# Adding up groups of weight rows with W as the moving operand, and a last unit in four parts with the large store issued later

## The chip, the cores and the metric

The kernel runs on one core of one Trainium2 chip. The metric is the device time of one execution in microseconds; of several executions the median is taken.

## The reference

Eight inputs matter: `x` (32 x 64 x 1024, so 2048 tokens), 32 weight corrections `wq` (32 x 1024 x 1024, int32, 128 MiB), their scales, a zero point for each, a bias correction, and a base weight and bias.

```python
dW = jnp.einsum('i,ijk->jk', scale * wscale, wq.astype(f32)) + jnp.dot(scale, wzp.astype(f32))
W = weight + dW
db = jnp.einsum('i,ij->j', scale * bscale, bq.astype(f32)) + jnp.dot(scale, bzp.astype(f32))
b = bias + db
out = x + jnp.einsum('bsi,oi->bso', x, W) + b
```

Everything is fp32 or int32. The residual `x` is added by putting ones on the diagonal of W.

## The kernel before, in words

The 1024 output rows of W are worked off in 16 units of 64 rows (`UNITS`, `H`). For each unit the 32 corrections come from HBM in 8 tiles of 1 MiB (`NF`). In a tile, partition `4c + a` holds two neighbouring output rows (`r` = 0, 1) of correction group `a`, 2048 int32 in all. The tiles go through a ring of 5 buffers (`RING`); SyncE (SP) issues the load of tile t when VectorE has taken tile t - 5 (L129 to L133). Behind the tiles of a unit comes the base weight of the next one (`stage`, L137), to whose diagonal GpSimd adds ones.

VectorE (DVE) makes one instruction per tile (L212): tile times coefficient plus the running sum, 128 partitions x 2048, into `W[:, u % 2, :]`. After 8 of them each W row still lies spread over 4 partitions, the groups. TensorE (PE) adds those up and turns W at the same time, `turn_w` (L243 to L254): 16 matmuls with a 128 x 128 piece of W as the loaded operand and the 128 x 32 matrix `fold` as the moving one, into the PSUM tensor `turn`. ScalarE (ACT) takes the outcome to SBUF as `WT`, with the zero-point sum added (`take_w`, L312). Then PE makes the product of the unit: 2 banks (`PAIRS`) x 8 pieces of the inner dimension x 2 halves, 32 matmuls with 64 columns loaded and 512 moving (L276). The two halves `h` write PSUM partitions 0 to 63 and 64 to 127. ACT takes each bank to `yT` and adds the bias (`take_product`, L321), PE turns it back with four 128 x 128 transposes (`turn_back`, L259), and ACT writes it to `y` (`take_result`, L326). In the last unit these last copies are VectorE's (L218).

The orders are written out by hand, one instruction stream for each engine with semaphores between them. Between the products of units u and u + 1 PE makes turn_back(u, 0), turn_w(u + 1), turn_back(u, 1). In the last unit turn_back(15, 0) stands in the middle of the second bank's product (L272). SP's last transfers are one store of 7 MiB (L142), for the first 14 units, and two of 512 KiB (L145) for the last two units' columns:

```python
sp.wait_ge(banks_free, (UNITS - 2) * PAIRS)
sp.dma_start(out_rows[:, :, 0:(NB - 1) * P], y[:, :, 0:(NB - 1) * P]).then_inc(stored, 16)
for b in range(PAIRS):
    sp.wait_ge(banks_free, (UNITS - 1) * PAIRS + b + 1)
    sp.dma_start(out_rows[:, 2 * b * QT:2 * (b + 1) * QT, (NB - 1) * P:],
                 y[:, 2 * b * QT:2 * (b + 1) * QT, (NB - 1) * P:]).then_inc(stored, 16)
```

The prologue turns x: 128 transposes (L229), 16 copies (L305), and makes the bias with 32 one-column matmuls (L237).

Of the kernel before, what the change touches and what calls it, by code (L numbers as in the profile page):

```python
# [8 lines left out]
F32 = mybir.dt.float32  # L9
# [11 lines left out]
def cond_linear_residual(nc: bass.Bass, x, scale, wq, wscale, bq, bscale, zp, weight, bias, out):  # L21
# [20 lines left out]
    with ctx:  # L42
# [9 lines left out]
        stage = sb("stage", [P, SLOT])  # L52
        WT = sb("WT", [P, 2, KT, H])
# [20 lines left out]
        turn = ctx.enter_context(nc.psum_tensor("turn", [P, 2, KT * P], F32))  # L74
# [19 lines left out]
        summed = sem("summed")  # L94
        w_turned = sem("w_turned")
# [12 lines left out]

        def y_bank(u, b):

            return y[:, 2 * b * QT:2 * (b + 1) * QT, u * H:(u + 1) * H].rearrange("p (h t) o -> p t h o", h=2)
# [4 lines left out]
        def as_bank(u, b):  # L116
            return acc[:, bank(u, b), :].rearrange("p (t h o) -> p t h o", h=2, o=H)

# [3 lines left out]
        @block.sync  # L122
        def _(sp):
            for i in range(TT // X_TILE):
                sp.dma_start(y[:, i * X_TILE:(i + 1) * X_TILE, :], x_rows[:, i * X_TILE:(i + 1) * X_TILE, :]  # L125
                             ).then_inc(x_loaded[i], 16)
            for t in range(UNITS * NF):
                u, i = t // NF, t % NF
                if t >= RING:  # L129
                    sp.wait_ge(summed, t - RING + 1)  # L130
                sp.dma_start(ring[:, t % RING, :],  # L131
                             wq[i:N:NF, u * H:(u + 1) * H, :].rearrange("a (c r) k -> c a (r k)", r=2)
                             ).then_inc(tile_loaded[t % RING], 16)  # L133
# [13 lines left out]
            sp.wait_ge(stored, 16 * (1 + PAIRS))  # L147
# [22 lines left out]
        def _(dve):  # L170
# [45 lines left out]
            for b in range(PAIRS):  # L216
                dve.wait_ge(y_turned, (UNITS - 1) * PAIRS + b + 1)
                nc.vector.tensor_copy(y_bank(UNITS - 1, b), as_bank(UNITS - 1, b)).then_inc(banks_free, 1)  # L218

        @block.tensor  # L220
        def _(pe):
            pe.wait_ge(ident_ready, 1)
            for t in range(TT):
# [4 lines left out]
                for k in range(KT):  # L228
                    mm = nc.tensor.transpose(turn[:, t % 2, k * P:(k + 1) * P],  # L229
                                             y[:, t, k * P:(k + 1) * P], ident[:, :])  # L230
# [12 lines left out]
            def turn_w(u):  # L243
# [18 lines left out]

            turn_w(0)
            pe.wait_ge(b_taken, 1)
            for u in range(UNITS):

                pe.wait_ge(WT_ready, u + 1)
                for b in range(PAIRS):
                    if u >= 2:
                        pe.wait_ge(banks_free, (u - 2) * PAIRS + b + 1)  # L270
                    for k in range(KT):
                        if u == UNITS - 1 and b == 1 and k == 2:  # L272
                            turn_back(u, 0)
# [5 lines left out]
                if u + 1 < UNITS:  # L279
                    turn_back(u, 0)  # L280
                    turn_w(u + 1)
                turn_back(u, 1)

        @block.scalar
        def _(act):
# [17 lines left out]
            for t in range(TT):  # L303
                act.wait_ge(x_turned, t + 1)
                nc.scalar.copy(xT[:, :, t * P:(t + 1) * P],  # L305
                               turn[:, t % 2, :].rearrange("k (j p) -> k j p", p=P)).then_inc(xT_ready, 1)
# [20 lines left out]

            take_w(0)
            for u in range(UNITS):
                take_product(u, 0)  # L330
                take_product(u, 1)
                if u + 1 < UNITS:
                    take_result(u, 0)
                    take_w(u + 1)
                    take_result(u, 1)
# [27 lines left out]
```

## Time and profile before

| | us |
|---|---|
| median of 3 runs | 389.85 (389.16 to 390.18) |
| the profiled execution | 387.96 |
| its span, first to last instruction | 385.9 |
| outside the span | 2.06 |
| mean granted TensorE clock | 0.896 |

The three runs were made without a profile; the profiled execution is one of its own, 1.89 us under their median. Busy time is what an engine spends on instructions of the program; PE's weight loads are kept apart as PEld and overlap its matmuls. A PE clock of 1.00 is 2.4 GHz, 0.50 is 1.2 GHz.

### The profile page before, as it was taken

Reading aid. Unit: us, or ns where it says so; the run is one execution under the profiler, and the core shown is the slowest. Engines: PE = TensorE matmul, PEld = TensorE weight load, DVE = VectorE, ACT = ScalarE, POOL = GpSimd, SP = SyncE. Lnnn points to the kernel's source line nnn. Section 1 sums busy time; section 2 is a strip of 40 time slices with the busy share of each in tenths; the row PEclk is TensorE's granted clock in tenths of the full one; section 3 lists DMA queues with packets and bytes.
Section 4 is the critical chain, followed back from the end, with each engine's and each line's share of the span. In section 5 each row is a group of like instructions: output and inputs, shape, how many; then the busy total and the mean of one; then the engine's idle time right before and its main releaser. Section 6 shows DMA issues by size and latency. Waiting matters only on the chain.

```text
span 385.9 us, 4348 instructions
## 1 busy us (share of the span) xinstructions
PE 347.3 (90%) x1856; PEld 171.3 (44%) x1856; DVE 305.1 (79%) x142; ACT 64.8 (17%) x96; POOL 33.0 (9%) x44
## 2 busy tenths in 40 slices
PE   0990379999999999999999999999999999999994
PEld 0970373445444353535353536353443535353531
DVE  0018998989999898989898988989998999899200
ACT  1681000111111110202020202011111112020200
POOL 3000002020100102020202020100202020200000
PEclk9996557999898989898989999898989898989899
DMA  7999999999999999999999999999999999999953
GB/s 255 428 393 420 421 419 422 421 419 422 423 419 421 419 423 421 420 422 420 420 419 423 421 422 419 423 423 418 422 419 423 420 422 421 419 424 417 416 222 109
DMA packets 24564, 155.65 MB, mean 403 GB/s; under 512 B 3009, under 2 KB 5057, under 8 KB 7138
## 3 DMA queue, kind: packets, MB, share of 16 engines
q1 hardware_dynamic: 23872, 154.94, 97.2%
q10 hardware_dynamic: 674, 0.45, 0.4%
q8 instruction: 14, 0.23, 0.2%
q14 instruction: 4, 0.03, 0.0%
HBM read 146.99 MB, written 8.39 MB: 403 GB/s over the span
## 4 chain that ended last, share of the span: by engine, by line
DMA 60%; DVE 25%; PE 10%; issue 1%; SPq 1%; ACT 1%; DVEq 0%
DMA ring<-_itok_Bx4096x_dram 60%; DVE W L212 25%; PE acc L276 8%; PE turn L251 2%; SPq L131 1%; SPq L125 0%; PE acc L259 0%; ACT WT L315 0%; ACT yT L321 0%; DVE y L218 0%; DVEq L209 0%; DVEq L211 0%; DVE zp_colf L191 0%; DVE b_coef L190 0%; DVE W L193 0%
## 5 line engine op out<-in xcount | busy, mean ns | idle before, releaser
L212 DVE SCALAR_TENSOR_TENSOR W<-ring,coef_f,W 128x2048 f32<-128x2048 int32 x112 | 263.4, 2352 | 24.0 <-DMA ring<-_itok_Bx4096x_dram 13.6
L276 PE MATMUL acc<-xT,WT 128*64 128x512 f32 x1024 | 246.5, 643 | 4.9 <-ACT WT L315 4.9
L276 PEld LDWEIGHTS acc<-xT,WT 128*64 128x64 f32 x1024 | 77.0, 149 | 163.7 <-issue 155.8
L251 PE MATMUL turn<-fold,W 128*128 128x32 f32 x512 | 62.7, 283 | 6.3 <-DVE W L212 6.2
L251 PEld LDWEIGHTS turn<-fold,W 128*128 128x128 f32 x512 | 61.9, 201 | 7.4 <-issue 6.3
L321 ACT ACTIVATE yT<-acc,b_col 128x512 f32<-128x512 f32 x32 | 22.0, 688 | 230.2 <-PE acc L276 230.2
L167 POOL TENSOR_TENSOR stage<-stage,pick 128x32 f32<-128x32 f32 x32 | 29.7, 949 | 300.0 <-DMA stage<-in_L_cond_weight_dram 300.0
L212 DVE SCALAR_TENSOR_TENSOR W<-ring,coef_f,stage 128x2048 f32<-128x2048 int32 x16 | 37.6, 2352 | 11.6 <-DMA ring<-_itok_Bx4096x_dram 11.6
L229 PE MATMUL turn<-ident,y 128*128 128x128 f32 x128 | 18.6, 307 | 11.0 <-DMA y<-in_x_dram 10.2
L259 PE MATMUL acc<-ident,yT 128*128 128x128 f32 x128 | 21.5, 292 | 0.8 <-ACT yT L321 0.8
L229 PEld LDWEIGHTS turn<-ident,y 128*128 128x128 f32 x128 | 16.5, 159 | 12.8 <-issue 10.5
L259 PEld LDWEIGHTS acc<-ident,yT 128*128 128x128 f32 x128 | 15.2, 154 | 14.7 <-issue 13.0
L315 ACT ACTIVATE WT<-turn,zp_sum 128x512 f32<-128x512 f32 x16 | 11.0, 687 | 58.2 <-PE turn L251 58.2
L218 DVE COPY y<-acc 128x512 f32<-128x512 f32 x2 | 1.4, 692 | 22.0 <-PE acc L259 22.0
L326 ACT COPY y<-acc 128x512 f32<-128x512 f32 x30 | 17.4, 579 | 0.3 <-PE acc L259 0.2
L305 ACT COPY xT<-turn 128x1024 f32<-128x1024 f32 x16 | 15.8, 1014 | 6.9 <-PE turn L229 6.8
L237 PE MATMUL acc<-b_coef,W 33*64 33x1 f32 x64 | 3.6, 243 | 11.3 <-DVE W L193 11.3
L175 DVE TENSOR_TENSOR coef<-scale_all,wscale_all 128x32 f32<-128x32 f32 x1 | 0.2, 191 | 15.4 <-DMA zp_all<-in__lenS_dram 15.4
L237 PEld LDWEIGHTS acc<-b_coef,W 33*64 33x64 f32 x64 | 3.5, 222 | 11.5 <-DVE W L193 11.5
L172 DVE TENSOR_REDUCE fold<-pick 128x32 f32<-128x128 f32 x1 | 0.4, 369 | 4.0 <-POOL pick L159 4.0
L308 ACT COPY b_col<-acc 128x16 f32<-128x16 f32 x1 | 0.2, 173 | 13.9 <-PE acc L237 13.9
L305 ACT ACT_TABLE_LOAD x1 | 1.3, 1283 | 6.6 <-issue 6.6
(17 smaller groups left out, 6.2 us busy)
## 6 DMA issues: line engine op xcount, KB each, us to landing
ring<-_itok_Bx4096x_dram SPq DMA_DIRECT2D x128, 1024.0 KB, 10.6
y<-in_x_dram SPq DMA_DIRECT2D x4, 2048.0 KB, 15.8
out_dram<-y SPq DMA_DIRECT2D x1, 7168.0 KB, 26.8
stage<-in_L_cond_weight_dram SPq DMA_DIRECT2D x15, 256.0 KB, 10.0
out_dram<-y SPq DMA_DIRECT2D x2, 512.0 KB, 3.2
stage<-in_L_cond_weight_dram ACTq DMA_DIRECT2D x1, 256.0 KB, 19.6
W<-in_itok_Bx_dram ACTq DMA_DIRECT2D x1, 128.0 KB
scale_all<-in_condB_scale_dram ACTq DMA_DIRECT2D x1, 16.0 KB, 9.1
```

Of the source, the lines that this page charges most:

```text
L131: sp.dma_start(ring[:, t % RING, :], wq[i:N:NF, u * H:(u + 1) * H, :].rearrange("a (c r) k -> c a (r k)", r=2)).then_inc(tile_loaded[t % R ...
L167: nc.gpsimd.tensor_tensor(diag, diag, pick[:, 0, :], ALU.add).then_inc(resid_added, 1)
L212: nc.vector.scalar_tensor_tensor(out=part, in0=ring[:, t % RING, :], scalar=coef_f[:, i:i + 1], in1=part if i else stage[:, :], op0=ALU.mu ...
L229: mm = nc.tensor.transpose(turn[:, t % 2, k * P:(k + 1) * P], y[:, t, k * P:(k + 1) * P], ident[:, :])
L237: mm = nc.tensor.matmul(acc[p0:p0 + H, 0, u:u + 1], b_rows[:, u * H:(u + 1) * H], b_coef[:, :], start=True, stop=True)
L251: mm = nc.tensor.matmul(turn[:, u % 2, at:at + G], W[:, u % 2, r * IN + k * P:r * IN + (k + 1) * P], fold[:, :], start=True, stop=True)
L259: mm = nc.tensor.transpose(acc[:, bank(u, b), t * P:(t + 1) * P], yT[:, b, t * P:(t + 1) * P], ident[:, :])
L276: mm = nc.tensor.matmul(acc[h * H:(h + 1) * H, bank(u, b), :], WT[:, u % 2, k, :], xT[:, k, at:at + BANK], start=(k == 0), stop=(k == KT - 1))
L305: nc.scalar.copy(xT[:, :, t * P:(t + 1) * P], turn[:, t % 2, :].rearrange("k (j p) -> k j p", p=P)).then_inc(xT_ready, 1)
L315: nc.scalar.activation(WT[:, u % 2, :, :].rearrange("k j (c r) -> k j c r", r=2), turn[:, u % 2, 0:KT * H].rearrange("k (j r c) -> k j c r ...
L321: nc.scalar.activation(yT[:, b, :], acc[:, bank(u, b), :], ACT.Identity, bias=b_col[:, u:u + 1]).then_inc(yT_ready, 1)
L326: nc.scalar.copy(y_bank(u, b), as_bank(u, b)).then_inc(banks_free, 1)
```

## The change

Three edits. First, `turn_w` becomes two steps. `add_w(u)` makes 4 matmuls with `fold` as the loaded operand (32 columns) and W moving, 512 columns at a time; the four write PSUM partitions 0 to 31, 32 to 63, 64 to 95 and 96 to 127, each on its own group of 32 columns of the array. ACT takes the outcome to SBUF (`folded`, 128 x 512, zero-point sum added here), PE turns it with 4 transposes of 128 x 128, and ACT copies to `WT`. VectorE's wait for a free W buffer goes by `w_added` where it went by `w_turned`. Second, the last unit's product is made in four parts of 256 columns in place of two banks of 512, each with its own copy by ACT, 2 transposes, copy by VectorE and store of 256 KiB. Third, the 7 MiB store also waits until tile 126 of 128 has landed.

```diff
+            t = UNITS * NF - 2
+            sp.wait_ge(tile_loaded[t % RING], 16 * (t // RING + 1))
             sp.wait_ge(banks_free, (UNITS - 2) * PAIRS)
             sp.dma_start(out_rows[:, :, 0:(NB - 1) * P], y[:, :, 0:(NB - 1) * P]).then_inc(stored, 16)
-            for b in range(PAIRS):
-                sp.wait_ge(banks_free, (UNITS - 1) * PAIRS + b + 1)
-                sp.dma_start(out_rows[:, 2 * b * QT:2 * (b + 1) * QT, (NB - 1) * P:],
-                             y[:, 2 * b * QT:2 * (b + 1) * QT, (NB - 1) * P:]).then_inc(stored, 16)
+            for q in range(Q):
+                sp.wait_ge(banks_free, (UNITS - 1) * PAIRS + q + 1)
+                sp.dma_start(out_rows[:, q * QT:(q + 1) * QT, (NB - 1) * P:],
+                             y[:, q * QT:(q + 1) * QT, (NB - 1) * P:]).then_inc(stored, 16)
...
-                        dve.wait_ge(w_turned, u - 1)
+                        dve.wait_ge(w_added, u - 1)
...
-            for b in range(PAIRS):
-                dve.wait_ge(y_turned, (UNITS - 1) * PAIRS + b + 1)
-                nc.vector.tensor_copy(y_bank(UNITS - 1, b), as_bank(UNITS - 1, b)).then_inc(banks_free, 1)
+            for q in range(Q):
+                dve.wait_ge(y_turned, (UNITS - 1) * PAIRS + q + 1)
+                nc.vector.tensor_copy(last_y(q), last_turned(q)).then_inc(banks_free, 1)
...
+            def add_w(u):
                 pe.wait_ge(summed, (u + 1) * NF)
                 if u >= 2:
+                    pe.wait_ge(w_folded, u - 1)
+                for j in range(4):
+                    rows = W[:, u % 2, j % 2 * IN:(j % 2 + 1) * IN].rearrange("p (m h k) -> p h m k", h=2, k=P)
+                    mm = nc.tensor.matmul(turn[j * G:(j + 1) * G, u % 2, :], fold[:, :], rows[:, j // 2, :, :],
+                                          start=True, stop=True)
+                mm.then_inc(w_added, 1)
+            def turn_w(u):
+                pe.wait_ge(w_folded, u + 1)
+                if u >= 2:
                     pe.wait_ge(WT_ready, u - 1)
-                for k in range(KT):
-                    for r in range(2):
-                        at = (2 * k + r) * G
-                        mm = nc.tensor.matmul(turn[:, u % 2, at:at + G],
-                                              W[:, u % 2, r * IN + k * P:r * IN + (k + 1) * P], fold[:, :],
-                                              start=True, stop=True)
+                for m in range(KT // 2):
+                    mm = nc.tensor.transpose(turn[:, 2 + u % 2, m * P:(m + 1) * P], folded[:, m * P:(m + 1) * P],
+                                             ident[:, :])
...
-                if u + 1 < UNITS:
-                    turn_back(u, 0)
-                    turn_w(u + 1)
+                add_w(u + 1)
+                turn_back(u, 0)
+                turn_w(u + 1)
                 turn_back(u, 1)
+            def back(q):
+                pe.wait_ge(yT_ready, (UNITS - 1) * PAIRS + q + 1)
+                for t in range(QT // 2):
+                    mm = nc.tensor.transpose(acc[:, last_bank(q), t * P:(t + 1) * P],
+                                             yT[:, q % 2, t * P:(t + 1) * P], ident[:, :])
+                mm.then_inc(y_turned, 1)
...
+            for q in range(Q):
+                pe.wait_ge(banks_free, (UNITS - 3 if q < PAIRS else UNITS - 2) * PAIRS + q % PAIRS + 1)
+                for k in range(KT):
+                    for h in range(2):
+                        at = q * BANK + h * (BANK // 2)
+                        mm = nc.tensor.matmul(acc[h * H:(h + 1) * H, last_bank(q), 0:BANK // 2],
+                                              WT[:, (UNITS - 1) % 2, k, :], xT[:, k, at:at + BANK // 2],
+                                              start=(k == 0), stop=(k == KT - 1))
+                mm.then_inc(bank_done, 1)
+                if q:
+                    back(q - 1)
+            back(Q - 1)
...
+            def take_folded(u):
+                act.wait_ge(w_added, u + 1)
+                if u:
+                    act.wait_ge(w_turned, u)
+                nc.scalar.activation(folded[:, :], turn[:, u % 2, :], ACT.Identity,
+                                     bias=zp_sum[:, 0:1]).then_inc(w_folded, 1)
             def take_w(u):
                 act.wait_ge(w_turned, u + 1)
-                nc.scalar.activation(WT[:, u % 2, :, :].rearrange("k j (c r) -> k j c r", r=2),
-                                     turn[:, u % 2, 0:KT * H].rearrange("k (j r c) -> k j c r", r=2, c=G),
-                                     ACT.Identity, bias=zp_sum[:, 0:1]).then_inc(WT_ready, 1)
+                nc.scalar.copy(WT[:, u % 2, :, :].rearrange("k j (c r) -> k j r c", r=2),
+                               turn[:, 2 + u % 2, :].rearrange("k (j r c) -> k j r c", r=2, c=G)).then_inc(WT_ready, 1)
...
-                    take_result(u, 0)
-                    take_w(u + 1)
-                    take_result(u, 1)
+                take_folded(u + 1)
+                take_w(u + 1)
+                take_result(u, 0)
+                take_result(u, 1)
+            for q in range(Q):
+                if q >= 2:
+                    act.wait_ge(y_turned, (UNITS - 1) * PAIRS + q - 1)
+                act.wait_ge(bank_done, (UNITS - 1) * PAIRS + q + 1)
+                nc.scalar.activation(yT[:, q % 2, 0:BANK // 2], acc[:, last_bank(q), 0:BANK // 2], ACT.Identity,
+                                     bias=b_col[:, UNITS - 1:UNITS]).then_inc(yT_ready, 1)
```

How instructions move is seen in the built order (the size is that of what is written; one row of a matmul here is one call of the code). On PE, between the product of unit 14 and that of unit 15, it read before:

```order
L259 MATMUL acc<-ident,yT 128x128 [waits yT_ready]
L259 MATMUL acc<-ident,yT 128x128 x3
L251 MATMUL turn<-fold,W 128x32 [waits WT_ready,summed]
L251 MATMUL turn<-fold,W 128x32 x15
L259 MATMUL acc<-ident,yT 128x128 [waits yT_ready]
L259 MATMUL acc<-ident,yT 128x128 x3
```

and reads now:

```order
L271 MATMUL turn<-W,fold 32x512 [waits w_folded,summed]
L271 MATMUL turn<-W,fold 32x512 x3
L287 MATMUL acc<-ident,yT 128x128 [waits yT_ready]
L287 MATMUL acc<-ident,yT 128x128 x3
L280 MATMUL turn<-ident,folded 128x128 [waits WT_ready,w_folded]
L280 MATMUL turn<-ident,folded 128x128 x3
L287 MATMUL acc<-ident,yT 128x128 [waits yT_ready]
L287 MATMUL acc<-ident,yT 128x128 x3
```

The step that waits for VectorE's sums (`summed`) now stands ahead of both turn_backs, and a second step, which waits for ACT, stands between them. On PE at the very end, the last 16 of the 64 product matmuls of unit 15 and what follows them now read:

```order
L326 MATMUL acc<-xT,WT 64x256 [waits banks_free]
L326 MATMUL acc<-xT,WT 64x256 x15
L315 MATMUL acc<-ident,yT 128x128 [waits yT_ready]
L315 MATMUL acc<-ident,yT 128x128
L315 MATMUL acc<-ident,yT 128x128 [waits yT_ready]
L315 MATMUL acc<-ident,yT 128x128
```

where before one product of 32 calls of 512 columns was cut by 4 transposes after call 20 and ended by 4 more. Part q - 1 is turned back behind the product of part q, so the turns of parts 2 and 3 both lie behind the last matmul. On SP the end of the stream was

```order
L137 DMA stage<-in_L_cond_weight_dram 32x2048 [waits summed]
L131 DMA ring<-in_itok_Bx4096x_0_255_dram 128x1x2048 [waits summed] x10
L142 DMA out_dram<-y 2048x1x896 [waits banks_free]
L145 DMA out_dram<-y 128x8x128 [waits banks_free] x2
L42 UNCONDITIONAL_BRANCH [waits stored]
```

and is

```order
L154 DMA stage<-in_L_cond_weight_dram 32x2048 [waits summed]
L148 DMA ring<-in_itok_Bx4096x_0_255_dram 128x1x2048 [waits summed] x10
L162 DMA out_dram<-y 2048x1x896 [waits banks_free,tile_loaded1]
L165 DMA out_dram<-y 128x4x128 [waits banks_free] x4
L42 UNCONDITIONAL_BRANCH [waits stored]
```

with one wait more ahead of the large store, and four small stores in place of two.

## Rows read from the trace of the kernel before

**Rows 1.** The page: busy time by engine, and GB/s in 40 slices.

```profile
PE 347.3 (90%) x1856; PEld 171.3 (44%) x1856; DVE 305.1 (79%) x142; ACT 64.8 (17%) x96; POOL 33.0 (9%) x44
GB/s 255 428 393 420 421 419 422 421 419 422 423 419 421 419 423 421 420 422 420 420 419 423 421 422 419 423 423 418 422 419 423 420 422 421 419 424 417 416 222 109
```

**Rows 2.** A window: length, busy PE, PEld, DVE, ACT, POOL, PE clock, DMA share, GB/s.

```profile
318.50:339.10 20.60, 20.24 (x105) 9.20 (x104) 18.82 (x8) 3.13 (x6) 2.01 (x2) 0.92 1.01 421
```

**Rows 3.** Timeline of DVE, start and length; then issues and landings of two loads and the large store.

```profile
341.76 17.14 DVE L212 SCALAR_TENSOR_TENSOR W<-ring,coef_f,W 128x2048 f32<-128x2048 int32 x7
...
L131 SPq DMA_DIRECT2D ring<-_itok_Bx4096x_dram x2: 535/535/535, 344.1 to 346.6; - x2
...
DMA to landing us min/median/max: 9.9/9.9/9.9
...
L142 SPq DMA_DIRECT2D out_dram<-y x1: 602/602/602, 347.2 to 347.2; - x1
...
DMA to landing us min/median/max: 26.8/26.8/26.8
```

**Rows 4.** The chain of waits from 339 us on: start, length, what.

```profile
343.67 15.35 PE acc L276 x64
359.01 0.59 PE acc L259 x4
359.61 3.51 PE turn L251 x32
363.14 0.70 ACT WT L315
363.88 10.33 PE acc L276 x40
374.21 0.59 PE acc L259 x4
374.80 5.33 PE acc L276 x24
380.14 0.70 ACT yT L321
380.89 0.67 PE acc L259 x4
381.58 0.69 DVE y L218
```

**Rows 5.** Timeline at the end, and sixteen transposes of the prologue.

```profile
372.76 0.14 PEld L276 LDWEIGHTS acc<-xT,WT 128*64 128x64 f32 x2 [0.29 <-issue]
373.19 0.14 PEld L276 LDWEIGHTS acc<-xT,WT 128*64 128x64 f32 x2 [0.29 <-issue]
...
378.64 1.46 PE L276 MATMUL acc<-xT,WT 128*64 128x512 f32 x6
...
382.30 0.39 SPq L145 DMA_DIRECT2D out_dram<-y  x1
...
25.38 1.97 PE L229 MATMUL turn<-ident,y 128*128 128x128 f32 x16 [0.37 <-DMA y<-in_x_dram]
```

**Rows 6.** Windows by the clock, columns as in rows 2.

```profile
18.00:30.00 12.00, 10.53 (x84) 8.77 (x82) 2.43 (x8) 10.62 (x12) 0.47 (x2) 1.00 1.00 397
...
358.95:363.59 4.64, 4.62 (x42) 4.38 (x40) 0.00 (x0) 1.62 (x3) 0.00 (x0) 1.00 1.03 419
363.60:367.00 3.40, 3.12 (x8) 1.00 (x10) 0.00 (x0) 0.70 (x2) 0.00 (x0) 0.50 1.03 422
...
383.00:385.10 2.10, 0.00 (x0) 0.00 (x0) 0.00 (x0) 0.00 (x0) 0.00 (x0) 0.75 0.83 249
```

**Rows 7.** The page: groups of instructions, busy us, mean ns of one, idle before.

```profile
L212 DVE SCALAR_TENSOR_TENSOR W<-ring,coef_f,W 128x2048 f32<-128x2048 int32 x112 | 263.4, 2352 | 24.0 <-DMA ring<-_itok_Bx4096x_dram 13.6
L326 ACT COPY y<-acc 128x512 f32<-128x512 f32 x30 | 17.4, 579 | 0.3 <-PE acc L259 0.2
L305 ACT COPY xT<-turn 128x1024 f32<-128x1024 f32 x16 | 15.8, 1014 | 6.9 <-PE turn L229 6.8
```

More of the change, by code:

```diff
@@ L52, in cond_linear_residual @@
         stage = sb("stage", [P, SLOT])
+        folded = sb("folded", [P, BANK])
         WT = sb("WT", [P, 2, KT, H])
@@ L73, in cond_linear_residual @@
         acc = ctx.enter_context(nc.psum_tensor("acc", [P, Q, BANK], F32))
-        turn = ctx.enter_context(nc.psum_tensor("turn", [P, 2, KT * P], F32))
+        turn = ctx.enter_context(nc.psum_tensor("turn", [P, 4, BANK], F32))
         tile_loaded = [sem(f"tile_loaded{s}") for s in range(RING)]
@@ L94, in cond_linear_residual @@
         summed = sem("summed")
+        w_added = sem("w_added")
+        w_folded = sem("w_folded")
         w_turned = sem("w_turned")
@@ L107, in cond_linear_residual, with x_turn @@
         bq_rows = W[0:N, 1, OUT:2 * OUT].bitcast(I32)
+        def x_turn(t):
+            return turn[:, t % 2 * 2:t % 2 * 2 + 2, :].rearrange("p s f -> p (s f)")
         def y_bank(u, b):
@@ L117, in as_bank, with last_bank, last_turned, last_y @@
             return acc[:, bank(u, b), :].rearrange("p (t h o) -> p t h o", h=2, o=H)
+        def last_bank(q):
+            return (bank(UNITS - 1, 0) + q) % Q
+        def last_turned(q):
+            return acc[:, last_bank(q), 0:BANK // 2].rearrange("p (t h o) -> p t h o", h=2, o=H)
+        def last_y(q):
+            return y[:, q * QT:(q + 1) * QT, OUT - H:OUT].rearrange("p (h t) o -> p t h o", h=2)
         def paired_rows(rows):
@@ L138, in _ @@
                                  ).then_inc(stage_loaded, 16)
+            t = UNITS * NF - 2
+            sp.wait_ge(tile_loaded[t % RING], 16 * (t // RING + 1))
             sp.wait_ge(banks_free, (UNITS - 2) * PAIRS)
             sp.dma_start(out_rows[:, :, 0:(NB - 1) * P], y[:, :, 0:(NB - 1) * P]).then_inc(stored, 16)
-            for b in range(PAIRS):
-                sp.wait_ge(banks_free, (UNITS - 1) * PAIRS + b + 1)
-                sp.dma_start(out_rows[:, 2 * b * QT:2 * (b + 1) * QT, (NB - 1) * P:],
-                             y[:, 2 * b * QT:2 * (b + 1) * QT, (NB - 1) * P:]).then_inc(stored, 16)
-            sp.wait_ge(stored, 16 * (1 + PAIRS))
+            for q in range(Q):
+                sp.wait_ge(banks_free, (UNITS - 1) * PAIRS + q + 1)
+                sp.dma_start(out_rows[:, q * QT:(q + 1) * QT, (NB - 1) * P:],
+                             y[:, q * QT:(q + 1) * QT, (NB - 1) * P:]).then_inc(stored, 16)
+            sp.wait_ge(stored, 16 * (1 + Q))
         @block.gpsimd
@@ L228, in _ @@
                 for k in range(KT):
-                    mm = nc.tensor.transpose(turn[:, t % 2, k * P:(k + 1) * P],
+                    mm = nc.tensor.transpose(x_turn(t)[:, k * P:(k + 1) * P],
                                              y[:, t, k * P:(k + 1) * P], ident[:, :])
@@ L261, in turn_back @@
                 mm.then_inc(y_turned, 1)
+            add_w(0)
             turn_w(0)
             pe.wait_ge(b_taken, 1)
-            for u in range(UNITS):
+            for u in range(UNITS - 1):
                 pe.wait_ge(WT_ready, u + 1)
@@ L271, in _ @@
                     for k in range(KT):
-                        if u == UNITS - 1 and b == 1 and k == 2:
-                            turn_back(u, 0)
                         for h in range(2):
@@ L278, in _ @@
                     mm.then_inc(bank_done, 1)
-                if u + 1 < UNITS:
-                    turn_back(u, 0)
-                    turn_w(u + 1)
+                add_w(u + 1)
+                turn_back(u, 0)
+                turn_w(u + 1)
                 turn_back(u, 1)
+            def back(q):
[4 more added lines that the diff above has]
+                mm.then_inc(y_turned, 1)
+            pe.wait_ge(WT_ready, UNITS)
+            for q in range(Q):
[10 more added lines that the diff above has]
+            back(Q - 1)
         @block.scalar
@@ L305, in _ @@
                 nc.scalar.copy(xT[:, :, t * P:(t + 1) * P],
-                               turn[:, t % 2, :].rearrange("k (j p) -> k j p", p=P)).then_inc(xT_ready, 1)
+                               x_turn(t).rearrange("k (j p) -> k j p", p=P)).then_inc(xT_ready, 1)
             act.wait_ge(b_done, 1)
@@ L326, in take_result @@
                 nc.scalar.copy(y_bank(u, b), as_bank(u, b)).then_inc(banks_free, 1)
+            take_folded(0)
             take_w(0)
-            for u in range(UNITS):
+            for u in range(UNITS - 1):
                 take_product(u, 0)
                 take_product(u, 1)
-                if u + 1 < UNITS:
-                    take_result(u, 0)
-                    take_w(u + 1)
-                    take_result(u, 1)
+                take_folded(u + 1)
[8 more added lines that the diff above has]
+                                     bias=b_col[:, UNITS - 1:UNITS]).then_inc(yT_ready, 1)
 _INS = ['x', 'condB_scale', 'itok_Bx4096x4096_0_255', 'condB_wscale', 'itok_Bx4096_0_255', 'condB_bscale',
```

1 line of the change is left out of this document (removed).

## The prediction

> **What bounds the kernel now.** I read the page first. PE is busy 90% and VectorE 79% of the span, but the transfers run at 416 to 424 GB/s in nearly every slice up to the last two [rows 1]. In one unit's stretch (20.60 us) the DMA share is 1.01, PE works 20.24 us and VectorE 18.82 [rows 2]: loads set the pace, and both engines just fit under them. So work saved in PE in the middle of the kernel buys nothing as long as it stays under 20.6 us per unit; what counts is what follows the last tile.
>
> Then the loads at the end. The last tile (number 127) is issued at 346.6 and lands 9.9 us later, at 356.5. VectorE runs its last seven sums without a pause from 341.76 to 358.90, and one sum takes 2.35, so the last one starts at 356.55, as its tile lands [rows 3, 7]. I call 358.90 the end of the sums. The large store, issued at 347.2 behind tile 127, lands 26.8 us later, at 374.0 [rows 3].
>
> Last the chain of waits [rows 4]. At 358.90 PE is not free: it finishes unit 14's product and turns (to 359.60), then comes turn_w of 3.51, ACT's copy of 0.70, and the last product starts at 363.88. It reaches to 380.12 with four transposes inside, and 0.70 of ACT, 0.67 of PE and 0.69 of VectorE follow. The last small store goes out at 382.30 [rows 5], its data flow in 383.0 to 385.1 [rows 6], and the span ends at 385.9. Everything behind 358.90, 27.0 us, is on the path.
>
> **The middle of the kernel: nothing.** Per unit the change takes 32 instructions of turn_w (3.51) off PE and gives it 4 long matmuls, 4 transposes and two waits for ACT; ACT gets one copy of 0.58 more beside about 3.1 us of work in 20.6 [rows 2, 7]. From the sums' end to the product's start it needs 3.2 us (below), and the product 15.35 [rows 4], so PE uses about 18.6 of 20.6 us. The loads cover it; without that cover each unit would show the difference. VectorE's wait for a W buffer looks back two units and costs nothing. ACT's copies of results come later by some 3 us, which only a product two units on waits for.
>
> **The head of the last unit: -1.8.** Unit 14's product starts near 339.1 + 3.2 = 342.3 and ends near 357.7, before 358.90, so PE stands ready. The new chain:
> - add_w. One call of a matmul in fp32 is two instructions. In the product two of them, one in each half of the columns, start together every 0.43 us (373.19 less 372.76), and the last takes 0.60 (1.46 for three such pairs is 0.43 + 0.43 + 0.60) [rows 5]. With all four column groups at once, the 4 calls are 2 steps: 0.43 + 0.60 = 1.03. If only two groups run at once it is 4 steps, 1.89; one by one it is 8 steps, 3.6. The trace has two groups at once and none with four. I take the first: it is nearest to the pairs, whose two members start together and lose nothing by it, and I keep both ends.
> - ACT to `folded`, 0.70, as the same form takes now; four transposes, 0.67; ACT's plain copy of 512, 0.58 [rows 4, 7].
> - four handovers of some 0.04 and 0.05 to start: 0.2.
>
> The sum is 3.2, against 363.88 - 358.90 = 4.98. turn_back(14, 0) fits into the wait for ACT, and turn_back(14, 1) into the next.
>
> **The last product: +0.3.** Its columns are the same: 64 calls of 256 for 32 of 512. The price of a cut: this product with one cut takes 16.24 (363.88 to 380.12), unit 14's without one 15.35 [rows 4], so about 0.8. Transposes themselves stand 0.11 apart (16 in 1.97 against 4 in 0.66) [rows 4, 5], so a cut with two of them costs 0.55. Two cuts now lie inside where there was one: 1.1 - 0.8 = +0.3. The stretch of low clock at its start, 363.60 to 367.00 at 0.50 with 3.12 us of work in it [rows 6], I leave in at its price of today, 1.56.
>
> The smaller matmuls are where I looked for a rule against the change. Each pair has two weight loads of 0.14 us, which start with the pair before it and leave 0.29 us idle of 0.43 [rows 5]. At 256 columns the pair takes 0.215 and the loads still fit, so I take 0; the other end is all of the 0.14 exposed, 64 x 0.14 = +9. The Trainium skill (TensorE: Matmul & The Clock Gate, "The mechanism") says that a weight load overlaps a running matmul only where the row group differs. All matmuls here use all rows, and the trace disagrees: by the rule unit 14's 32 pairs would take 32 x 0.57 = 18.2 us where 15.35 stands with slow clock and all.
>
> **The end: -1.4.** Let T be the end of the last product. Now T to the span's end is 5.78 (380.12 to 385.9). With 256 columns ACT saves 256 x 0.85 ns = 0.22 (1024 elements in 1014 ns against 512 in 579), PE 2 x 0.11, VectorE 256 x 1.15 ns = 0.29 (2048 in 2352) [rows 5, 7]. Part 3 is in `y` at T + 1.4. But part 2 is turned back only behind T too: copied at T + 0.85, its packets run from 0.7 behind the issue (382.30 to 383.0), and 256 KiB take half of 2.1 us [rows 5, 6]: T + 1.6 to T + 2.6. Those of part 3 follow to T + 3.6, and 0.8 (385.1 to 385.9) brings the end at T + 4.4.
>
> **The held-back store: 0.** Tile 126 lands at 354.05 (344.1 and 9.9), so the store goes out 6.9 us later; but now too its data move only behind tile 127's, and 7.34 MB at 419 GB/s [rows 6] are 17.5 us, from 356.5 to 374.0, which is where it lands. Issued at 354.1 it finds its first turn at about the same time: bounds 374.0 and 375.0. Parts 0 and 1 queue behind it; part 2 is not due before 379. The loads gain nothing either: tile 127 came 9.9 us behind its issue, like the tile before the store was there. Behind the new wait on SP only stores are queued.
>
> **Sum.** -1.8 + 0.3 - 1.4 = -2.9. Against the profiled execution that is 387.96 - 2.9 = 385.1. That execution is 1.89 under the median, with nothing in it that says why, so I take the difference alone: 389.85 - 2.9 = **387.0**.
>
> **Rivals.**
> 1. *The clock stays high.* Now it falls once per unit, behind the 32-column matmuls: 1.00 from 358.95 to 363.59 and 0.50 right after [rows 6]. These are gone. For: add_w is as dense as the product. Against: PE idles over 1 us before it and waits twice for ACT. It saves 1.56: **385.4**.
> 2. *The clock falls earlier,* in the idle time before the sums' end, so that the head runs at 1.2 GHz too: add_w +0.86, transposes +0.33, product as now: **388.2**. The Trainium skill (TensorE: Matmul & The Clock Gate, Part 4) says that transposes don't count as busy for the clock, which would make this case and even a low clock throughout likelier, as the change puts transposes in place of matmuls. The trace speaks against it: from 18 to 30 us PE does nothing but transposes, at 1.00 [rows 6].
> 3. *The column groups don't run four at once.* Two: +0.86, **387.9**. One by one: +2.6, **389.6**, no change; then the extra ACT step has eaten the gain at the head.
> 4. *Weight loads show in the 256-column matmuls* (slower). Each pair that takes over 0.215 + 2.9 / 64 = 0.26 us turns the result round; with 0.14 exposed it is 0.355, +9 us, **396**. Against it stands the idle 0.29 above.
> 5. *The change in order does nothing,* since the real limit of the end is the stores: the large one takes 26.8 us from its issue whenever issued, lands at 354.1 + 26.8 = 380.9, and four small ones (1.05 us each) follow to 385.1, end 385.9: **389.9**. Against: its 17.5 us are data at full rate.
>
> **How the numbers follow.** Forecast 0.37, rival 1 0.22, rival 2 0.13, rival 3 with two groups 0.08 and one by one 0.07, rival 4 0.06, rival 5 0.04, and 0.03 that something else keeps it where it is. A measurement of this kernel can tell about 0.3%, 1.2 us, from no change. Faster by more: the first four cases, 0.80, less 0.04 for those near the edge: 0.76. Within: 0.16. Slower: rival 4 and the loss side of 5, 0.08. The range reaches from rival 1, with half of the spread of the runs (0.5) under it, 384.8, to the one-by-one case, 389.7. It leaves out rivals 4 and 5 and the rest, 0.13, and allows 0.05 for a sum that comes out beyond its bounds.
>
> **What would show it.** In the profile after: the sums end again near 358.9 (else the loads changed); the four add_w matmuls' first instructions start together and take about 1.0 in all; the product of unit 15 starts 3.2 behind the sums; PE clock 0.50 for one stretch at its start, as now; pairs of 256 columns 0.215 apart; the large store lands near 374; the span ends 4.4 behind the last product. The prediction is wrong if loads stop earlier or later, if groups queue, or if a pair takes over 0.26.

## The result and the profile after

The changed kernel takes 384.32 us (median of 4, 383.69 to 385.02) against 389.5 for the kernel before (median of 4, 389.07 to 390.18): ratio 0.9865, 95% interval 0.9842 to 0.9887, so 5.2 us faster. The ratio is the time after to the time before. The forecast was 2.9 us and the range ended at 384.8; the direction was right and the size was not. The profiled execution took 384.83, 3.1 us under the profiled execution of before (387.96): that pair of executions differs by nearly what was forecast, the medians by 2 us more. The agreement of the pair is luck, as the parts below show.

The page of the changed kernel, the lines that answer to [rows 1, 7]:

```profile
PE 308.3 (81%) x1600; PEld 130.4 (34%) x1600; DVE 305.4 (80%) x144; ACT 75.0 (20%) x114; POOL 32.9 (9%) x44
GB/s 255 428 382 420 423 420 420 423 421 420 421 419 420 422 422 420 418 424 423 418 422 420 420 424 420 422 421 419 421 420 424 419 421 423 421 421 400 377 401 123
L271 PE MATMUL turn<-W,fold 128*32 128x512 f32 x128 | 20.5, 718 | 43.5 <-DVE W L232 43.5
```

PE has lost 39 us of work and now stands 43.5 us in front of add_w, waiting for VectorE's sums; before, turn_w had such a wait of 6.2 us in the whole kernel. VectorE and the loads are unchanged. The chain of waits behind the last sum, start and length, for [rows 4]:

```profile
356.46 2.36 DVE W L232
...
358.87 1.76 PE turn L271 x8
360.63 1.05 PE acc L287 x4
361.68 0.87 PE turn L280 x4
...
362.57 0.62 ACT WT L372
...
363.24 7.13 PE acc L326 x64
370.37 0.37 PE acc L315 x2
370.74 3.60 PE acc L326 x32
374.34 0.37 PE acc L315 x2
374.71 3.63 PE acc L326 x32
...
378.95 0.46 PE acc L315 x2
...
379.42 0.42 DVE y L238
```

The sums end at 358.82, where they ended before. The head, from there to the product, takes 4.4 us and not 3.2; the product takes 15.1 (363.24 to 378.33) where it took 16.24; the end, from T on, 4.5 (to 382.8). The windows (length, busy PE, PEld, DVE, ACT, POOL, clock, DMA share, GB/s) say why:

```profile
358.83:362.30 3.47, 3.43 (x16) 1.75 (x17) 0.00 (x0) 0.69 (x1) 0.00 (x0) 0.54 1.02 408
363.20:378.30 15.10, 15.06 (x133) 9.37 (x134) 0.85 (x2) 2.38 (x5) 0.00 (x0) 1.00 0.82 309
```

The low clock (0.54 in the mean, nearly all of it at 1.2 GHz) now lies on the head and not on the product, whose clock is 1.00 throughout. Against the first trace of before the head gives 0.6 us (forecast 1.8), the product gives 1.1 (forecast: a loss of 0.3) and the end gives 1.3 (forecast 1.4). Two misses, of 1.2 and of 1.4 us, go opposite ways and cancel.

### The profile page after: what moved, and what is told of

Read it like the earlier page. It is cut to its first block, busy times and chain, and to the rows that moved or that the text cites. A ratio compares the mean times of both kernels' runs of the same rounds, so it can differ in the third digit from the quotient of the medians.

```text
span 382.8 us, 3890 instructions
## 1 busy us (share of the span) xinstructions
PE 308.3 (81%) x1600; PEld 130.4 (34%) x1600; DVE 305.4 (80%) x144; ACT 75.0 (20%) x114; POOL 32.9 (9%) x44
## 4 chain that ended last, share of the span: by engine, by line
DMA 68%; DVE 23%; PE 5%; issue 1%; SPq 1%; ACT 0%; DVEq 0%; ACTq 0%
DMA ring<-_itok_Bx4096x_dram 68%; DVE W L232 23%; PE acc L326 4%; SPq L148 1%; SPq L142 0%; PE turn L271 0%; PE acc L315 0%; PE acc L287 0%; PE turn L280 0%; ACT WT L372 0%; ACT yT L397 0%; DVE y L238 0%; DVEq L229 0%; DVEq L231 0%; DVE zp_colf L211 0%
## 5 line engine op out<-in xcount | busy, mean ns | idle before, releaser
L303 PE MATMUL acc<-xT,WT 128*64 128x512 f32 x960 | 213.7, 603 | 2.2 <-ACT WT L372 2.2
L303 PEld LDWEIGHTS acc<-xT,WT 128*64 128x64 f32 x960 | 68.5, 141 | 138.8 <-issue 133.2
L377 ACT ACTIVATE yT<-acc,b_col 128x512 f32<-128x512 f32 x30 | 20.6, 687 | 192.1 <-PE acc L303 192.1
L271 PE MATMUL turn<-W,fold 128*32 128x512 f32 x128 | 20.5, 718 | 43.5 <-DVE W L232 43.5
L287 PE MATMUL acc<-ident,yT 128*128 128x128 f32 x120 | 27.9, 377 | 0.0
L287 PEld LDWEIGHTS acc<-ident,yT 128*128 128x128 f32 x120 | 20.0, 193 | 15.1 <-issue 14.3
L366 ACT ACTIVATE folded<-turn,zp_sum 128x512 f32<-128x512 f32 x16 | 11.0, 688 | 53.8 <-PE turn L271 53.8
L355 ACT COPY xT<-turn 128x1024 f32<-128x1024 f32 x16 | 15.5, 1015 | 7.3 <-PE turn L249 7.3
L280 PE MATMUL turn<-ident,folded 128*128 128x128 f32 x64 | 15.6, 391 | 1.6 <-ACT folded L366 1.6
L326 PE MATMUL acc<-xT,WT 128*64 128x256 f32 x128 | 14.5, 381 | 0.2 <-ACT WT L372 0.2
L372 ACT COPY WT<-turn 128x512 f32<-128x512 f32 x16 | 10.1, 628 | 17.4 <-PE turn L280 17.4
L280 PEld LDWEIGHTS turn<-ident,folded 128*128 128x128 f32 x64 | 10.3, 199 | 6.5 <-ACT folded L366 6.0
## 6 DMA issues: line engine op xcount, KB each, us to landing
out_dram<-y SPq DMA_DIRECT2D x1, 7168.0 KB, 20.6
```

The source lines that it names most:

```text
L271: mm = nc.tensor.matmul(turn[j * G:(j + 1) * G, u % 2, :], fold[:, :], rows[:, j // 2, :, :], start=True, stop=True)
L280: mm = nc.tensor.transpose(turn[:, 2 + u % 2, m * P:(m + 1) * P], folded[:, m * P:(m + 1) * P], ident[:, :])
L287: mm = nc.tensor.transpose(acc[:, bank(u, b), t * P:(t + 1) * P], yT[:, b, t * P:(t + 1) * P], ident[:, :])
L303: mm = nc.tensor.matmul(acc[h * H:(h + 1) * H, bank(u, b), :], WT[:, u % 2, k, :], xT[:, k, at:at + BANK], start=(k == 0), stop=(k == KT - 1))
L326: mm = nc.tensor.matmul(acc[h * H:(h + 1) * H, last_bank(q), 0:BANK // 2], WT[:, (UNITS - 1) % 2, k, :], xT[:, k, at:at + BANK // 2], star ...
L355: nc.scalar.copy(xT[:, :, t * P:(t + 1) * P], x_turn(t).rearrange("k (j p) -> k j p", p=P)).then_inc(xT_ready, 1)
```

## The experiments

Twelve further runs were made, each with its own times of the kernel before beside it; the medians of these lie between 389.2 and 389.45. By *lag* I mean the start of turn_w (or add_w) of a unit less the end of that unit's sums.

**1. The kernel before, again.** No edit.

> The kernel before, unchanged, to see what its other executions look like. Theory A (clock): the low-clock stretches fall elsewhere in each execution, and PE, which has only 0.4 us per unit to spare, falls behind the sums in most of them; median near 389.5, ratio 1.00, and a profile whose time is above 388.5 shows PE starting the last turn_w over 1 us behind the sums' end at 358.9. Theory B (loads): the slower executions have slower loads, and the sums' end moves to 360 or later while PE still starts right behind it. Theory C: the part after the last product or outside the span differs.

Median 389.41 of 12 (388.72 to 391.05), beside 389.45 of 29 (387.96 to 391.09): the execution that I had read was as fast as the fastest of these 29. The profile of this one, at 389.66 us, timeline of VectorE and then the chain:

```profile
341.75 17.15 DVE L212 SCALAR_TENSOR_TENSOR W<-ring,coef_f,W 128x2048 f32<-128x2048 int32 x7
```

```profile
340.68 3.51 PE turn L251 x32
...
344.21 0.70 ACT WT L315
...
344.96 15.62 PE acc L276 x64
360.57 0.59 PE acc L259 x4
361.16 3.51 PE turn L251 x32
```

The sums end at 341.75 + 17.15 = 358.90, but PE starts the last turn_w at 361.16, 2.3 us later (the first instruction, which overlaps the transposes ahead of it, 2.1). PE stops in this round only for ACT's copy, and goes round in 361.16 - 340.68 = 20.48 us. In the round before, the sums of one unit ended 20.55 us after those of the last; in most rounds it is 20.5. In this last round it is 19.85 (19.8 to 20.0 in every trace). The likely cause, which no run tests: no base weight of a next unit is loaded among the last unit's tiles, and 256 KiB at 421 GB/s [rows 2] are 0.62 us, an estimate. So the last round adds 0.5 to 0.7 us to PE's lag in each trace of the old turn_w with a full product in unit 14, whatever the lag was. The late start that theory A forecast is there, and nothing that B or C forecast. What A says of the clock is not borne out in that form: the low stretch lies at the same place of nearly every unit in both traces. Worked out for each unit from the two traces, the lag is:

```
unit              1     2     3     5     8     9     10    12    14    15
as first read     4.44  2.66  2.15  1.48  1.30  0.05  0.06  0.05  0.05  0.54
again             3.64  3.49  3.40  3.19  3.15  3.12  1.81  1.69  1.46  2.10
```

It begins in unit 0, where PE has stood idle for 6.2 us and then runs turn_w in 7.0 us at a clock of 0.50 (this trace, "again"):

```profile
50.76 7.01 PE L251 MATMUL turn<-fold,W 128*128 128x32 f32 x32 [6.17 <-DVE W L212]
58.72 15.38 PE L276 MATMUL acc<-xT,WT 128*64 128x512 f32 x64 [0.96 <-ACT WT L315]
74.03 0.66 PE L259 MATMUL acc<-ident,yT 128*128 128x128 f32 x4
74.52 3.66 PE L251 MATMUL turn<-fold,W 128*128 128x32 f32 x32
```

(timeline of PE). After that it shrinks here by 0.15 per unit at most, but for one pause of the loads of about 1.3 us (in unit 10 here and in unit 9 of the other), which takes 1.3 of it back. The execution that I had read began with more, 4.44, but its unit 1 had no low stretch (13.95 us of product for 15.5, a round of 18.8), and its rounds came up to 20.48 only over the next six units. So it had 1.30 left at the pause, which used it up; the 0.54 at its end is what the short last round made.

**2. Only the groups.** The changed kernel's add_w, turn_w, take_folded and take_w, and ACT's order, with the last unit, its stores and its copies as before. PE's order in this edit:

```diff
                 if u + 1 < UNITS:
-                    turn_back(u, 0)
-                    turn_w(u + 1)
+                    add_w(u + 1)
+                    turn_back(u, 0)
+                    turn_w(u + 1)
                 turn_back(u, 1)
```

> Only the group edit (add_w, folded, transposes), with the old last unit and old stores. By the sums of the prediction -1.8 us, 387.7. Theory A (PE was behind in most executions of the kernel before): it also gives back the lag, 4 us or so in all, 385.5 to 386.5. Theory B: -1.8, 387.7.

384.76 (4 runs, 384.69 to 384.81), ratio 0.9877, interval 0.9856 to 0.9897: -4.7 us, and the executions lie 0.1 apart where those of before lie over 3 apart. The chain:

```profile
356.60 2.36 DVE W L230
...
359.00 1.11 PE turn L269 x8
...
360.14 0.70 ACT folded L344
...
360.88 0.67 PE turn L278 x4
...
361.57 0.62 ACT WT L350
...
362.24 8.80 PE acc L303 x40
371.04 0.59 PE acc L285 x4
371.63 5.33 PE acc L303 x24
```

This is the head of the prediction row by row: add_w 1.11 (forecast 1.03), head 3.28 (3.2). The lag is 0.06 in every unit from 2 on, after 0.38 in unit 1: a PE unit with 3 us of slack takes it back at once. The last product has no low clock here, 14.74 us (362.24 to 376.98); neither theory had that, and the time lies under both of their forecasts. The edit alone gives nearly the whole result.

One thing more is in this trace. From unit 2 to unit 10 PE stands idle for 3.1 to 3.3 us ahead of each add_w, and yet the clock stays at 1.00 over all of these 190 us (a window, and the row of add_w in unit 5):

```profile
88.00:278.00 190.00, 151.35 (x768) 53.59 (x764) 172.94 (x75) 33.52 (x55) 18.73 (x18) 1.00 1.01 421
```

```profile
153.16 1.06 PE L269 MATMUL turn<-W,fold 128*32 128x512 f32 x8 [3.29 <-DVE W L230]
```

Only behind the pause of the loads in unit 11, with 4.7 us of idle time, does it fall, and then once in each of four units.

**3. Only the last unit in four parts.** VectorE's part of the edit:

```diff
-            for b in range(PAIRS):
-                dve.wait_ge(y_turned, (UNITS - 1) * PAIRS + b + 1)
-                nc.vector.tensor_copy(y_bank(UNITS - 1, b), as_bank(UNITS - 1, b)).then_inc(banks_free, 1)
+            for q in range(Q):
+                dve.wait_ge(y_turned, (UNITS - 1) * PAIRS + q + 1)
+                nc.vector.tensor_copy(last_y(q), last_turned(q)).then_inc(banks_free, 1)
```

> Only the last unit in four parts, with the old turn_w and the large store issued as before. By the sums of the prediction +0.3 - 1.4 = -1.1 us, 388.4 against 389.5, by theory A and B alike. If the group edit gives only 1.8, this one has to give 3.

388.73 (12 runs), ratio 0.9974 (0.9956 to 0.9991), -0.7, with the forecast -1.1 inside the interval. Its profiled execution has a lag of 2.29, like that of experiment 1. From the product's start to T it takes 16.78 where experiment 1 takes 16.40 (+0.4, forecast +0.3), and from T to the end 4.4 against 5.8 (-1.4, as forecast).

**4. Only the store held back.**

```diff
+            t = UNITS * NF - 2
+            sp.wait_ge(tile_loaded[t % RING], 16 * (t // RING + 1))
             sp.wait_ge(banks_free, (UNITS - 2) * PAIRS)
```

> Only the large store held back until tile 126 has landed. Forecast 0.0 (389.5), with the store landing 0.5 to 1 us later than 373.9. The rival: without the store behind them the last loads land earlier in typical executions, and this alone gives 1 to 2 us.

389.55 (12 runs), ratio 0.9995 (0.9976 to 1.0015): nothing, as forecast. The sums end at 359.0. The store, issued at 354.1, lands 20.0 us later, at 374.1, within 0.2 of before, where 0.5 to 1 later was forecast.

**5. Half of unit 0's product left out** of the kernel before.

```diff
-                    for k in range(KT):
+                    for k in range(KT if u else KT // 2):
```

> The kernel before with half of unit 0's product left out (the upper half of the inner dimension; unit 0's output is partial). Theory A1: PE's lag behind the sums is made once, in unit 0, whose product starts 8 us behind its turn_w at a low clock, and is carried through all units, since PE's unit of 20.48 us leaves 0.1 against the loads' 20.55; without it the last turn_w starts within 0.6 us of the sums' end and the median goes from 389.45 to 387.4 to 388.0. Theory A2: PE's units are too long by themselves, the lag comes back within a few units, and the median stays at 389.4.

388.12 (12 runs, 387.49 to 389.83), ratio 0.9976 (0.9956 to 0.9995): -1.1, between the two. Five of the executions lie at 387.5 to 387.8, the others at 388.1 to 389.8. The profiled one (389.50) is among the longest: the lag is gone in unit 1 (0.05), but PE then runs unit 1's turn_w at the low clock, its product starts 7.5 us behind and not 4.4, and the lag of unit 2 is 2.97, carried to 1.89 at the end. So A1 is right in that the lag is carried, and wrong in that unit 0 alone makes it.

**6. A filler in PE's idle time,** in the changed kernel, from unit 2 on.

```diff
+                if u >= 1:
+                    for k in range(2):
+                        for h in range(2):
+                            nc.tensor.matmul(turn[h * H:(h + 1) * H, 2 + (u + 1) % 2, :], WT[:, u % 2, k, :],
+                                             xT[:, k, 0:BANK], start=True, stop=True)
                 add_w(u + 1)
```

> The changed kernel with 4 extra matmul calls (1.7 us of dense work whose outcome nobody reads) in PE's idle time ahead of each add_w from unit 2 on. If the low clock at the head of the last unit comes from that idle time, the head is 3.2 and the last product starts at 362.1 with the clock at 1.00 throughout: 383.3 to 383.6, and all executions alike. Rival: the waits for ACT between add_w and the product cause it; then no change, 384.3. A loss would mean that the filler is not hidden.

383.69 (4 runs, 383.66 to 383.88), ratio 0.9858 (0.9833 to 0.9883). Timeline of PE and windows of the last unit:

```profile
356.04 1.89 PE L310 MATMUL turn<-xT,WT 128*64 128x512 f32 x8
358.84 1.06 PE L271 MATMUL turn<-W,fold 128*32 128x512 f32 x8 [0.91 <-DVE W L232]
359.84 0.66 PE L287 MATMUL acc<-ident,yT 128*128 128x128 f32 x4
360.72 0.66 PE L280 MATMUL turn<-ident,folded 128*128 128x128 f32 x4 [0.22 <-ACT folded L371]
...
362.07 2.16 PE L331 MATMUL acc<-xT,WT 128*64 128x256 f32 x18 [0.26 <-ACT WT L377]
```

```profile
358.80:364.00 5.20, 4.67 (x38) 2.77 (x40) 0.00 (x0) 2.26 (x4) 0.00 (x0) 1.00 1.02 407
364.00:378.00 14.00, 13.73 (x122) 8.39 (x116) 1.27 (x3) 1.90 (x4) 0.00 (x0) 1.00 0.82 310
```

The same head, with its waits for ACT, stays at 1.00 and takes 3.23 (358.84 to 362.07) when 0.9 us of idle time are ahead of it, where it ran at 0.54 and took 4.4 behind 2.6 us. The rival falls, for the waits for ACT are the same. But idle time alone doesn't decide it: in experiment 2 the head ran at 1.00 behind 3.3 us. What the filler changes is how often the clock falls. From unit 2 on this trace has one low stretch, at 299.2 us, just behind the loads' pause; the changed kernel's two traces have 12 and 9, at the head of a unit or across head and product. The mean clock of the execution is 0.959, against 0.915.

**7. The filler ahead of the last unit only** (`if u == UNITS - 2:`).

> The same filler ahead of the last unit's add_w only. If the idle time right ahead of the sums' end is all that counts: as the filler in all units, 383.3 to 383.6. If the clock's fall was set going by earlier units: 383.6 to 384.3.

383.94 (4 runs, 383.76 to 384.51), ratio 0.9866. In the profiled execution (383.76) the earlier heads still swing between 3.2 and 4.6 us, and that of the last unit is 3.2. This lies in the second band of the forecast, but in 4 runs it can't be told from experiment 6.

**8. The changed kernel with the large store at once** (the two lines of experiment 4 taken out).

> The changed kernel with the large store issued right behind the last tile, as before. Forecast: no change, 384.3; the store lands near 373.9 where it now lands at 374.6, and the gap in the transfers at 353 to 355 us is gone. Rival: the loads end earlier with the store held back, and this kernel is slower by 0.5 or more.

383.83 (5 runs, 383.63 to 384.86), ratio 0.9867: no change. The transfers show what the wait does. Windows of this kernel and of the changed one:

```profile
353.00:355.00 2.00, 2.00 (x12) 0.63 (x10) 1.90 (x2) 0.00 (x0) 0.00 (x0) 1.00 1.00 413
```

```profile
353.00:355.00 2.00, 2.00 (x12) 0.72 (x10) 1.89 (x2) 0.00 (x0) 0.00 (x0) 1.00 0.53 221
```

Held back, the store leaves the transfer engines half empty for 2 us and lands at 374.6 (354.0 and 20.6); at once it lands at 372.4 (347.0 and 25.4), 1.5 us earlier than forecast. Tile 127 lands at 356.3 to 356.4 in both, and in both the span ends with the last small store, not with the large one.

**9. Half of unit 12's product left out** of the kernel before.

> The kernel before with half of unit 12's product left out (that unit's output is partial). Theory A, sharpened: a lag of PE made in units 0 and 1 is carried to the end because no later unit has slack; given 6.9 us of slack in unit 12 it is gone there and doesn't come back in the three units left. The last turn_w starts 0.5 to 0.7 behind the sums' end in every execution, the executions draw together (within 0.7 us of each other, where now they spread over 3), and the median falls from 389.4 to 387.9. Rival: the lag comes from units 13 to 15 themselves; then 389.4 and the same spread.

A miss, and the most telling run: 390.59 (12 runs), ratio 1.0027 (1.0012 to 1.0042). With less work it is *slower* by 1.1 us. The chain in the middle of its trace:

```profile
316.18 2.36 DVE W L212
...
318.58 7.04 PE turn L251 x32
325.62 0.91 PE acc L259 x4
326.52 15.71 PE acc L276 x64
342.23 0.59 PE acc L259 x4
342.82 3.51 PE turn L251 x32
```

The slack did take the lag away (0.42 in unit 12, 0.06 in unit 13). But PE then stood idle for 6.4 us, its clock fell to 0.50, turn_w took 7.04 in place of 3.5 (a window),

```profile
318.60:325.60 7.00, 7.00 (x33) 7.00 (x34) 6.64 (x3) 0.00 (x0) 0.00 (x0) 0.50 1.01 419
```

and the next unit went round in 24.1 us. The lag was 3.6 in unit 14 and 4.1 in unit 15. That is unit 0's story over again, brought about by the edit.

**10. The changed kernel, again.**

> The changed kernel once more. If the head's low clock (4.4 against 3.25, 1.1 us) comes and goes between executions, its times fall into two bunches, near 383.7 and near 384.9, and in no execution is PE late at the sums' end.

383.79 (4 runs: 383.67, 383.74, 383.85, 384.97). With the first four, eight executions: five at 383.67 to 383.85, three at 384.83 to 385.02. The two bunches are there. The profiled one (383.74) has the head at 3.23 in the last unit (timeline of PE), the one shown above (384.83) at 4.37:

```profile
358.94 1.07 PE L271 MATMUL turn<-W,fold 128*32 128x512 f32 x8 [1.71 <-DVE W L232]
...
362.17 2.16 PE L326 MATMUL acc<-xT,WT 128*64 128x256 f32 x18 [0.27 <-ACT WT L372]
```

So between these two executions the 1.1 us is the low clock on the head. For the other six it is inferred from their times alone.

**11. Filler in all units, store at once.**

> The changed kernel with the filler in all units and the large store issued at once. The store lands near 372.4 and nothing waits for it: 383.7, as with the filler alone. If it is over 0.3 under the filler alone (383.69), the held store did delay the small ones.

384.10 (4 runs, 383.69 to 384.40), ratio 0.9861: nothing gained, and 0.4 over the forecast. The store lands at 372.7. In the profiled one the sums end at 359.2, 0.2 to 0.5 later than elsewhere, with a lag of 0.05; why they do in that execution stays open.

**12. A little slack before the end:** 4 of 32 product calls left out in units 12, 13 and 14 of the kernel before.

```diff
-                    for k in range(KT):
+                    for k in range(KT - 2 if 12 <= u <= 14 and b == 1 else KT):
```

> The kernel before with 4 of 32 product calls (1.7 us) left out in each of units 12, 13 and 14 (a quarter of the inner dimension for half of the tokens; these outputs are partial). Theory A, as e9 left it: PE's lag is made where PE has stood idle and then runs turn_w at 1.2 GHz, and no unit of 20.48 us takes it back. Slack in portions of 1.7 us takes the lag back without a long idle stretch: the last turn_w starts within 0.1 us of the sums' end and the median falls from 389.4 to 387.2 to 387.7. Rival A3: even 1.7 us of idle time per unit lowers the clock for turn_w, and the median stays at 389 or above.

387.49 (12 runs), ratio 0.9959 (0.9936 to 0.9983), in the forecast band, but not drawn together: 386.0 to 386.2 (4), 387.4 to 387.5 (3), 388.6 to 389.0 (5). Both theories have their share. In the profiled one, of the fastest bunch (386.0), the lag is 0.06 in the last unit; but the clock did fall once behind such a portion, so that unit 13's turn_w took 5.8 us and the lag was 1.32 for one unit. The slower bunches have no trace. The chain of the profiled one:

```profile
358.89 3.77 PE turn L251 x32
...
362.69 0.70 ACT WT L316
...
363.43 8.80 PE acc L276 x40
372.23 0.59 PE acc L259 x4
372.82 5.33 PE acc L276 x24
```

No lag, and a last product without low clock, 14.72 us: the old ending at its best.

## Why the prediction was wrong in size

**Where it failed: the step from one execution to the median.** "That execution is 1.89 under the median, with nothing in it that says why, so I take the difference alone." There was something: its lag at the last turn_w was 0.54, and that of a typical execution is about 2. Time less lag is nearly one number: 387.96 - 0.54 = 387.4, 389.66 - 2.10 = 387.6 (experiment 1), 388.25 - 0.68 = 387.6 (experiment 4), 389.50 - 1.89 = 387.6 (experiment 5), 391.86 - 4.13 = 387.7 (experiment 9). So the median of 389.45 stands for a lag of about 1.9, which is 1.4 more than the 0.54 of the execution that I had read and nearly all of the 1.5 us between the two. The change removes all of it (0.05 to 0.06 in the last unit of every trace with the group edit). I had read "PE works 20.24 of 20.60 us" as cover. It was hardly slack: PE went round in 20.48 us against 20.5 in most rounds of the sums and 19.85 in the last, and had next to no way to catch up. "The middle of the kernel: nothing" was wrong for the same reason: the work saved there is worth what PE was behind.

**The low clock, mis-placed.** I left it in the last product at 1.56 in both kernels. With the group edit in it the last product ran at 1.00 in each of the seven traces. The low clock falls on the head instead, for 1.1 us (4.4 against 3.25), in one of the changed kernel's two traces and, by their times, in three of its eight executions; the other five fit full clock from the sums' end to T. My forecast, rival 1 and rival 2 had each half of it. Rival 1's price (1.56) was right; rival 2's head was right (+1.19 forecast, 1.1 measured), but it left the product low as well.

**The sum, corrected.** From 389.45: lag -1.9, head 4.4 to 3.25 -1.2, last product without low clock -1.6 (16.4 to 14.7), which is 384.75; the groups alone measured 384.76. Then the four parts: 383.69 (experiment 6) against 384.76 with the same clock, -1.1. Three in eight executions give back 1.1. The median lies between the bunches in one set of four and in the lower one in the other.

The miss itself, 387.0 against 384.3, is 2.7 us: 1.4 of lag, 1.6 of low clock that the product no longer has, less some 0.5 for the low clock on the head in half of the first four executions, and 0.35 because the kernel before took 389.5 beside the changed one and not the 389.85 that I subtracted from. That makes 2.8.

**What held.** The sums' end didn't move (358.8 to 359.0 in all but one trace). The four column groups ran at once: 1.11 us for add_w, so rival 3 fell. The two further cuts and the four-part ending came to +0.4 and -1.4, against +0.3 and -1.4. The held-back store was worth nothing (experiments 4 and 8), and rival 5 fell with it: the store's 26.8 us became 20.6. Rival 4 fell: 64 pairs of 256 columns with two cuts took 15.1 us, and with each weight load exposed it would have been 9 us more. The Trainium skill's sentence on weight loads (TensorE: Matmul & The Clock Gate, "The mechanism"), that they overlap only across row groups, is contradicted a second time. The same section of the Trainium skill also lets a load into the background weight buffer run ahead of matmuls in flight; whether that is what happens here, no run shows. Contradicted too, for this place, is the Trainium skill's sentence (TensorE: Matmul & The Clock Gate, Part 4) that transposes don't count as busy: with the filler ahead of it the same head, 12 transposes among 8 matmul instructions, ran at 1.00. Where the clock fell in units 2 and up of the new form, PE had stood idle just before, but it stood idle as long elsewhere (3.3 us in experiment 2) and the clock stayed up.

**What stays open:** what decides whether the clock falls on the head, why nearly every unit with the old turn_w has a low stretch while many with the new form have none, and whether the filler pays. Its four runs all lie in the lower bunch, but so do five of eight without it, and in the two comparisons on one chip the gain is 0.1 us (experiment 6 against 8, 383.69 and 383.83) and a loss of 0.3 (11 against 10), with the store issued otherwise in one kernel of each pair. The fastest kernel here, 383.69, is the changed one with the filler, at best 0.6 us under the changed kernel's first median.

## What to carry to other kernels

An engine that is busy 98% of a period may not be hidden by the one that is busy 100%: what puts it behind once stays until the other one pauses, so follow the wait "start less release" through all periods, not only in the last, and in more than one execution. Where a profiled execution is faster than the median, the difference belongs to the account; look for it before taking differences from it. To lighten an engine is worth its lag plus its share of the tail, and to lighten it in one place only can cost time, if it then idles and comes back at half the clock.

## What the runs showed of the hardware that was not expected

- Half a product less in one unit made the whole kernel 1.1 us slower: 6.4 us of idle time, then turn_w in 7.04 us in place of 3.5 at a granted clock of 0.50 (1.2 GHz), and a lag of 4.1 us at the end.
- While it was behind, PE with the old turn_w came to the same round of 20.48 us in every trace (the first one and experiments 1, 3, 4, 5, 9 and 12), with one low stretch per unit, right behind turn_w.
- In experiment 2 the clock stayed at 1.00 through nine units with 3.1 to 3.3 us of idle time ahead of each add_w.
- Two column groups and four ran at nearly the same rate for each: with four groups of 32 columns the first four of add_w's 8 instructions started within 0.02 us of each other and the second four 0.46 us later, against 0.43 between the pairs of the product, and the whole took 1.11 us.
- The loads pause once, somewhere in units 9 to 12, in every trace: 1.0 to 1.5 us in one unit, or (experiment 6) 0.5 and 0.7 in two.
- The last unit's sums end 19.8 to 20.0 us behind those of unit 14 in every trace, where other rounds take 20.5.
